# Spike updates two blocks later in the first feed-forward matmul, and four PSUM banks instead of two in the attention output projection

## What was changed

In the first matmul, spike `fc // 4` of the previous block is issued behind the square of `fc` = 3, 7, ..., 31 instead of 1, 5, ..., 29. In the output projection, the groups rotate over four PSUM banks instead of two, and TensorE waits for the addition four groups back instead of two.

```diff
                 P.emit("V", lambda E, par=par, fc=fc: E.tensor_mul(
                     h_t(fc), hh_t(par)[:], hh_t(par)[:]), inc=("v_h", 1))
-                if tb > 0 and fc % 4 == 1:
+                if tb > 0 and fc % 4 == 3:
                     emit_spike(tb - 1, fc // 4)
...
-                bank = (tt * DC + dc) % 2
-                P.wait("T", "v_wo", max(0, P.val("v_wo") - 1))
+                bank = (tt * DC + dc) % 4
+                P.wait("T", "v_wo", max(0, P.val("v_wo") - 3))
                 for pc in range(NP):
```

## The program it belongs to

```python
def ffn(x):                                  # W_fc 4096x1024, W_proj 1024x4096
    h = square(relu(x @ W_fc.T))
    y = h @ W_proj.T
    mem = 0; spikes = 0
    for _ in range(5):                       # integrate and fire
        mem = 0.9 * mem + y - (mem > 1)
        spikes += (mem > 1)
    return spikes / 5
x = x + 0.5 * ffn(layernorm(x))
x = x + attention(layernorm(x))              # 16 heads of 64, causal, one shared k and v
x = x + 0.5 * ffn(layernorm(x))
```

## Where the time went without the edit

| | us |
|---|---|
| median of 2 runs (2202.67 to 2221.36) | 2212.02 |
| the profiled execution's own time | 2213.91 |
| its span, slowest core (the eight cores: 2191.0 to 2212.3) | 2212.3 |
| TensorE matmul busy | 1477.8 (67%) |
| VectorE busy | 786.7 (36%) |
| ScalarE busy | 614.3 (28%) |

### Its profile

How to read it: one execution, slowest core, us unless ns; L and a number is a source line. 1 busy time by engine, 2 the same in 40 slices (tenths; PEclk the granted TensorE clock), 3 DMA queues, 4 the chain that set the end, 5 groups by cost and what they waited for, 6 DMA issues and landing times.

```text
span 2212.3 us, 20977 instructions; the slowest of 8 cores (2191.0 to 2212.3 us)
## 1 busy us (share of the span) xinstructions
PE 1477.8 (67%) x6244; PEld 584.3 (26%) x6244; DVE 786.7 (36%) x1530; ACT 614.3 (28%) x1644; POOL 78.3 (4%) x151
## 2 busy tenths in 40 slices
PE   0396859999992455444544554555394999999992
PEld 0132324444440111111111111111141444444441
DVE  0330057181708545443222211111135227263626
ACT  0321012020302000156555675666203303030200
POOL 2000100000002000000000000000100000000000
PEclk9777779999996788755555555555597999999996
DMA  9806821404033001035465576566822031313131
GB/s 230 161 0 176 197 64 27 135 1 152 1 114 46 16 16 28 5 64 111 92 114 109 111 132 125 106 113 124 142 105 90 7 134 53 131 65 124 72 110 57
DMA packets 315791, 202.54 MB, mean 92 GB/s; under 512 B 288394, under 2 KB 288522, under 8 KB 304418
## 3 DMA queue, kind: packets, MB, share of 16 engines
q1 hardware_dynamic: 293586, 104.28, 22.6%
q0 software_dynamic: 20944, 88.52, 15.0%
q10 hardware_dynamic: 1152, 8.39, 1.2%
HBM read 125.76 MB, written 25.25 MB: 68 GB/s over the span
## 4 chain that ended last, share of the span: by engine, by line
PE 50%; DMA 17%; DVE 16%; ACT 10%; issue 5%; DVEq 2%; SPq 0%; POOL 0%; ACTq 0%; POOLq 0%
PE pb L446 19%; PE pb L392 14%; DMA WB<-WB 8%; ACT WB L763 8%; DVE acc L339 5%; PE pb L657 5%; PE pb L540 3%; PE pb L814 3%; DMA X<-xin 2%; DMA Q<-wprojT 2%; DVEq L59 1%; DVE X L342 1%; DMA R_t<-r_d 1%; PE pb L679 1%; ACT Q L398 1%
## 5 line engine op out<-in xcount | busy, mean ns | idle before, releaser
L392 PE MATMUL pb<-Q,WB 128*128 128x512 bf16 x2048 | 468.6, 390 | 82.9 <-DVE Q L367 56.0
L446 PE MATMUL pb<-HB,Q 128*128 128x512 bf16 x2048 | 469.0, 394 | 48.5 <-DMA Q<-wprojT 23.5
L763 ACT ACTIVATE WB<-pb,ncb 128x512 bf16<-128x512 f32 (+3 forms) x640 | 389.2, 643 | 240.5 <-PE pb L740 129.5
L398 ACT ACTIVATE Q<-pb 128x512 bf16<-128x512 f32 x256 | 152.6, 597 | 777.0 <-PE pb L392 690.6
L735 PE MATMUL pb<-WB,Q 64*128 64x512 bf16 (+3 forms) x320 | 151.1, 494 | 251.0 <-ACT WB L763 245.4
L392 PEld LDWEIGHTS pb<-Q,WB 128*128 128x128 bf16 x2048 | 201.3, 100 | 349.4 <-issue 150.6
L446 PEld LDWEIGHTS pb<-HB,Q 128*128 128x128 bf16 x2048 | 205.6, 101 | 311.9 <-issue 107.0
L401 DVE TENSOR_TENSOR HB<-Q 128x512 bf16<-128x512 bf16 x256 | 104.6, 424 | 187.9 <-ACT Q L398 180.0
L740 PE MATMUL pb<-WB,Q 64*128 64x512 bf16 (+3 forms) x320 | 156.4, 510 | 0.0
L657 PE MATMUL pb<-WB 128*64 128x512 bf16 x544 | 122.7, 625 | 45.9 <-DMA WB<-WB 45.8
L748 DVE TENSOR_TENSOR pb<-pb,tri 128x128 f32<-128x128 f32 x256 | 76.7, 300 | 205.2 <-PE pb L740 190.6
(11 more groups left out here) (89 smaller groups left out, 764.2 us busy)
## 6 DMA issues: line engine op xcount, KB each, us to landing
Q<-wp POOLq DMA_DIRECT2D x56, 1024.0 KB, 5.1
X<-xin SPq DMA_DIRECT2D x8, 1024.0 KB, 27.4
WB<-wfcT POOLq DMA_DIRECT2D x16, 512.0 KB, 52.3
Q<-wprojT POOLq DMA_DIRECT2D x32, 256.0 KB, 12.3
wp<-Q SPq DMA_DIRECT2D x8, 1024.0 KB, 8.7
wf<-WB ACTq DMA_DIRECT2D x8, 1024.0 KB, 17.0
WB<-wf POOLq DMA_DIRECT2D x8, 1024.0 KB, 20.5
xout<-X SPq DMA_DIRECT2D x32, 256.0 KB, 2.5
```

The source lines that it names most:

```text
L392: P.emit("T", lambda E, par=par, dc=dc, fc=fc: E.matmul(PB[par][:], wfc_t(dc, fc), xn_t(dc)[:], start=(dc == 0), stop=(dc == DC - 1)), inc ...
L398: P.emit("A", lambda E, par=par: E.activation(hh_t(par)[:], PB[par][:], AF.Relu), inc=("a_rl", 1))
L446: st=st, sp=sp: E.matmul(PB[dc][:], wpe_t(par, fcl, dc), h_t(fc), start=st, stop=sp), inc=mark)
L763: b=(bA, bB)[hl], pc=pc, g=g, po=po: E.activation(p2_t(par, pc, hl, N), PB[b][:, 0:N], AF.Exp, bias=ncb[:, pc:pc + 1], scale=1.0, accum_ou ...
```

## A guess before measuring

The prediction took TensorE to set the time in the feed-forward parts. From 2212 us it took 10 us for shorter waits and 2 us for the clock, giving 2200 us, range 2186 to 2214.

## Measured

The kernel now needs 0.93% less time.

| | before | after |
|---|---|---|
| median, us | 2214.21 (21 runs) | 2191.77 (22 runs) |
| ratio, 95% interval | | 0.9907 [0.9886, 0.9929] |
| span of the profiled execution, slowest core, us | 2212.3 | 2187.7 |
| spans of the eight cores, us | 2191.0 to 2212.3 | 2170.2 to 2187.7 |

The kernel is faster by 0.93%, that is 0.0093 x 2214 = 20.6 us (15.7 to 25.2 by the interval). The prediction had 12 us. (The "two blocks" of the title are two column groups, `fc`, and not two of the blocks of 512 tokens.)

What follows compares the result with a forecast made beforehand.

Steps and rivals of the forecast that it cites:

- The wait: Before the second matmul, six later blocks: TensorE's wait for the last squares shrinks from 3.05 to about 1.35 us, 10 us less.
- the step that the stalls within the first matmul stay: TensorE's stalls within the first matmul total only 4.7 us and stay as they are.
- The clock: Behind the seam shown, clock 0.62 for 4.5 us loses about 1.7 us; sparing it adds 2 us in all.
- The spike stayed hidden: Moved last spike runs about 4.6 us beside the second matmul's first stage, which needs its bank after 6.3 us: hidden.
- The danger named: Last spike ends too late for bank 7; TensorE loses 1 to 2 us net, clock falls, six seams: about 2222 us.
- The banks: Output projection waits once, 11.0 us, for its weights and never for an addition, so four banks bring nothing.

## Afterwards

### Why the prediction was right, and its gain too small

**The main cause.** Before, the last spike update of a block (4.6 us on VectorE) ran ahead of the last two squares, and TensorE stood idle for 3.05 us until they came, six times in a core. Behind 31 of the 48 such waits on the eight cores the granted clock then fell from 1.00 to 0.50 (1.2 GHz) for some microseconds of the next matmuls. With the spike behind the last square the idling is 1.5 us, and the clock falls behind none of the 48. The kernel takes 0.9907 [0.9886, 0.9929] of the time before, 20.6 us less, where 12 us were forecast. By the traces 11 us come from the shorter waits and the blocks ahead of them, and 8 us from the matmuls behind them. Moving that one spike of each block and nothing else gave 0.9904 [0.9876, 0.9931].

**The wait was sized about right.** It was forecast to shrink from 3.05 to 1.35 us in six blocks, 10 us; it shrank to about 1.55 us, and the sum over all eight waits from 21.0 to 12.2 us, 8.8 us. The 1.35 us came from taking all six waits as 3.05 us; one of them was 2.87, and the two blocks without spikes wait 1.42 us. The traces show 11.1 us less with the wait and the first matmul taken together, of which about 2 us come from the other seven spikes: with them left at their old places it was 9.1 us. So the step that the stalls within the first matmul stay was wrong by about that much: on the slowest core there were 18 of them, 4.7 us, before and 13, 3.1 us, after. That the 10 us still came out near 11 is luck: a wait shortened by less and stalls that weren't expected to shrink partly cancel.

**The clock was mis-sized; this is the step that failed.** The prediction saw a lowered clock behind one seam, 0.62 over 4.5 us, a loss of 1.7 us, and added 2 us for all six. The same trace shows it behind four of the six seams of that core, and the ten us behind the six seams on all eight cores show a loss of 6.4 us a core. When the wait was kept and only the idling in it was filled with ten matmuls, the kernel took 0.9957 [0.9931, 0.9982], 9.5 us less (4.0 to 15.3 by the interval), and the clock stayed at 1.00 behind all 48 seams. The Trainium skill ("TensorE: Matmul & The Clock Gate", section "Why this matters for your kernels") advises against long idle gaps of TensorE between bursts of matmuls, because the clock goes back to half; the trace agrees for gaps of about 3.05 us at 31 of 48 seams, though not at the other 17, and for gaps of about 4.5 us at 48 of 48, and shows no fall at gaps of 1.5 us.

**A term that the prediction didn't have.** Some 2 us of the 8 us in the second matmuls are neither the wait nor the clock behind it: the second block's waits for weights took 2.9 us in the mean of the cores before and 1.3 after, and behind some of them the clock fell again. They are 1.3 to 1.5 us in the three kernels with the moved last spike and 2.4 to 2.9 us in the others; why, these runs don't show.

**The spike stayed hidden.** The danger named was that the moved spike ends too late for the PSUM bank that it reads. At every one of the 48 seams after the change it ended 1.85 to 2.16 us before TensorE needed the bank, and TensorE didn't stop.

**The banks bring nothing, as forecast.** The output projection waited once, for its weights, before and after. Four banks alone gave 0.9996 [0.9960, 1.0031].

**The wrong place costs as well.** With the spikes one group later than before, one square instead of two stood behind the last spike, but the spike itself started later: the wait grew from 3.05 to about 4.5 us, the clock fell at all 48 seams, and the kernel took 1.0087 [1.0050, 1.0124].

### What to carry to other kernels

Where one engine's side work sits between the pieces that the bottleneck waits for, look at the last piece ahead of each change of stage: the side work belongs behind it, as soon as its own deadline allows. Price an idle gap of TensorE by the gap plus the matmuls behind it, over all such gaps and all cores, and not from one of them; a filler run, which keeps the wait and takes away the idling, measures the second part by itself. Before a difference between two traces is put down to a change, compare the granted clock in stretches that the change leaves alone: here the trace of before held some 5 us that were not of the change. The wider buffer rotation was worth nothing here, where no wait for the buffer stood in the trace.

### What the runs showed of the hardware

The weight loads behind a seam of before show the two clocks (timeline: start us, us, engine, line, operation, idle before):

```profile
1999.70 6.63 PE L446 MATMUL pb<-HB,Q 128*128 128x512 bf16 x23 [3.05 <-DVE HB L401]
...
2001.79 0.15 PEld L446 LDWEIGHTS pb<-HB,Q 128*128 128x128 bf16 x1 [0.28 <-issue]
2002.22 0.15 PEld L446 LDWEIGHTS pb<-HB,Q 128*128 128x128 bf16 x1 [0.28 <-issue]
2002.64 3.41 PEld L446 LDWEIGHTS pb<-HB,Q 128*128 128x128 bf16 x16 [0.28 <-issue]
```

They start 0.43 us apart and then, from 2002.64, 3.41 / 16 = 0.21 us apart: TensorE's two levels of 1.2 and 2.4 GHz. The Trainium skill ("TensorE: Matmul & The Clock Gate", section "What's actually happening") lists two states of the clock gate, half and full; at these seams the trace agrees, over the whole profile it does not. In the profile of before the four cores of one die, 0 to 3, were granted 0.81 for a while, core 2 for example (us, PE busy (x), granted clock, DMA share, GB/s):

```profile
2110.00:2134.00 24.00, 23.75 (x109) 1.00 0.42 132
2136.00:2160.00 24.00, 23.82 (x91) 0.81 0.38 132
```

Its matmuls start 0.263 us apart there instead of 0.216. Cores 0 and 1 had this clock at other times than cores 2 and 3; what brings it, these runs don't show.

Two more things were not expected. The same wait of 3.05 us lowered the clock at some seams and not at others, also on one core (0.83, 0.83, 0.83, 1.00, 0.85, 1.00); what decides it, these runs don't show. And a longer wait lowered it not only more often but also more often for longer: the ten us were at 0.78 or less behind 36 of 48 waits of about 4.5 us, and behind 7 of the 96 waits of about 3.05 us in the profiles of before and of the kernel with four banks alone.
